# Decoder layer on eight cores: key copies and scores by halves of 64 rows, weight splits moved to GpSimd, a compact folding matrix

**Profile.** The page is one execution under the profiler, slowest core; times in us unless marked ns, Lnnn a source line. Parts: engine busy times, 40 slices in busy tenths (PEclk is TensorE's granted clock), DMA queues, the critical chain, the costliest instruction groups (busy, mean ns, idle before and its releaser), DMA issues.

```text
span 125.2 us, 3339 instructions; the slowest of 8 cores (122.2 to 125.2 us)
## 1 busy us (share of the span) xinstructions
PE 112.5 (90%) x1306; PEld 93.2 (74%) x1306; DVE 87.5 (70%) x237; ACT 70.0 (56%) x140; POOL 31.9 (26%) x60
## 2 busy tenths in 40 slices
PE   7787966999899998979998997999999899999991
PEld 2235855687774864869696887999899799999991
DVE  0566572874669579887989786879869667677751
ACT  4035959977998873356588577343344443434340
POOL 8342547993049320400002000002034200000000
PEclk9999999859999999999999999999999999999999
DMA  3928995000000008200000000000000000100001
GB/s 94 182 52 276 257 312 218 5 0 0 10 0 5 0 5 272 86 5 0 0 5 0 0 0 0 8 0 0 0 0 5 0 0 3 47 0 0 0 0 42
DMA packets 2559, 5.92 MB, mean 47 GB/s; under 512 B 240, under 2 KB 1776, under 8 KB 2160
## 3 DMA queue, kind: packets, MB, share of 16 engines
q1 hardware_dynamic: 2256, 5.25, 13.6%
q10 hardware_dynamic: 288, 0.46, 2.0%
HBM read 5.45 MB, written 0.26 MB: 46 GB/s over the span
## 4 chain that ended last, share of the span: by engine, by line
PE 61%; DMA 13%; DVE 11%; ACT 8%; issue 4%; SPq 1%; ACTq 0%; DVEq 0%
PE bank L1399 10%; PE bank L1118 9%; DMA raw_gate<-gate_in 9%; PE bank L1120 8%; PE bank L1119 8%; DMA proj<-proj_in 4%; PE bank L1124 3%; PE bank L1382 3%; PE bank L1317 3%; PE bank L1136 3%; PE bank L1335 2%; PE bank L1297 2%; DVE negm L852 2%; ACT HMK L538 2%; ACT KB L544 1%
## 5 line engine op out<-in xcount | busy, mean ns | idle before, releaser
L599 ACT ACTIVATE phi<-bank,rt 128x256 f32<-128x256 f32 x34 | 16.1, 473 | 23.7 <-PE bank L1120 23.7
L1399 PE MATMUL bank<-expf,raw_gate 128*128 128x256 f32 x60 | 17.8, 378 | 0.0
L939 DVE SCALAR_TENSOR_TENSOR upm<-bank,rt,phi 128x256 f32<-128x256 f32 x22 | 10.5, 478 | 6.6 <-ACT phi L599 6.6
L1118 PE MATMUL bank<-XTH,GATE 128*128 128x256 f32 x34 | 14.6, 428 | 0.0
L1118 PE MATMUL bank<-XTH,CH 128*128 128x256 f32 x32 | 10.8, 338 | 3.1 <-DVE CL L795 1.8
L804 DVE SCALAR_TENSOR_TENSOR phi<-expf,bank 128x512 f32<-128x512 f32 x11 | 7.4, 683 | 6.2 <-ACT expf L509 4.2
L1136 PE MATMUL bank<-zeros 128*128 128x512 bf16 x31 | 10.2, 462 | 0.9 <-POOL zeros L408 0.9
L852 DVE TENSOR_REDUCE negm<-bank 128x4 f32<-128x512 f32 x16 | 10.3, 683 | 1.0 <-PE bank L1297 0.9
L951 DVE TENSOR_TENSOR expf<-upm,bank 128x256 f32<-128x256 f32 x22 | 9.3, 422 | 2.4 <-PE bank L1382 0.5
L568 ACT ACTIVATE PT<-bank 128x512 f32<-128x512 f32 x16 | 8.7, 599 | 4.0 <-PE bank L1317 3.9
L359 POOL TENSOR_SCALAR veps<-mv 128x2 f32<-128x2 f32 x4 | 0.9, 226 | 39.1 <-DVE mv L765 39.1
(11 more groups left out here) (174 smaller groups left out, 298.2 us busy)
## 6 DMA issues: line engine op xcount, KB each, us to landing
raw_gate<-gate_in SPq DMA_DIRECT2D x1, 1088.0 KB, 11.4
raw_up<-up_in SPq DMA_DIRECT2D x1, 1088.0 KB, 14.1
raw_gate<-down_in SPq DMA_DIRECT2D x1, 1088.0 KB, 5.0
xat<-xat_in SPq DMA_DIRECT2D x1, 775.5 KB, 6.5
X<-x_in SPq DMA_DIRECT2D x2, 128.0 KB, 4.4
proj<-proj_in ACTq DMA_DIRECT2D x1, 256.0 KB, 5.4
ctxT<-ctx_in SPq DMA_DIRECT2D x1, 256.0 KB, 7.6
wqkv<-wqkv_in ACTq DMA_DIRECT2D x1, 192.0 KB, 3.4
```

Source lines behind the costliest of these rows:

```text
L599: act.activation(silu[n % 3], gu_bank[n % 2][:, 0:LW], ACT.Silu, bias=of(rt, RT, "gate_b")[:, u:u + 1]).then_inc(f_s, 1)
L939: dve.scalar_tensor_tensor(out=dst, in0=gu_bank[n % 2][:, LW:2 * LW], scalar=of(rt, RT, "up_b")[:, u:u + 1], in1=silu[n % 3], op0=ALU.add, ...
L1118: pe.matmul(dst, wh, mh, start=start, stop=False)
L1399: pe.matmul(dst, raw_down[:, u, :], hid[n % 4], start=first, stop=last).then_inc(f_d, 1)
```

**Old kernel.**

- time, median of 3 runs: 128.13 us (126.31 to 128.73)
- the profiled execution's own time: 127.34 us
- its span on the slowest core: 125.2 us (all cores: 122.2 to 125.2 us)
- TensorE matmul busy: 112.5 us, 90%
- TensorE weight load busy: 93.2 us, 74%
- VectorE busy: 87.5 us, 70%
- ScalarE busy: 70.0 us, 56%
- GpSimd busy: 31.9 us, 26%
- chain that ended last: TensorE 61%, DMA 13%, VectorE 11%, ScalarE 8%, issue 4%

**Computes.**

```python
x = x + linear_attention(layernorm(x))        # 8 heads of 16, blocks of 32 tokens, features elu(q @ proj) + 1
x = x + cross_attention(layernorm(x), ctx)    # 16 heads of 8, 128 queries x 128 keys, softmax
x = x + experts(layernorm(x))                 # router, best 8 of 32 experts, and one shared expert
# x: (32, 128, 128), ctx: (32, 128, 64), expert width 64
# scores = einsum('bhqd,bhkd->bhqk', qh, kh) * scale; attn = softmax(scores)
```

**Modification.** The masked copies per key group go from four of 128 rows to two; copy `e` keeps head `e` of each half of 64 rows. Every score product becomes one on rows 0 to 63 and one on rows 64 to 127, each into a bank of its own; a bank now holds two heads of both sequences instead of four heads of one. GpSimd does the high parts of the gate and cross weights and all routing weights. The folding matrix is loaded as 132 columns instead of 512 and spread by four ScalarE copies. The centring of the QKV weights is done in three parts, two key buffers are added, `SEL` has its own memory, and there is one warm-up product fewer. The loops written out one by one are the same calls.

```diff
-WARM_UPS = 13
+WARM_UPS = 12
-        KS = [sb(f"KS{i}", [P, CORE_W], F32R) for i in range(2)]
-        KB = [sb(f"KB{i}", [P, LANES * NB, 4, P], F32R) for i in range(XG)]
+        KS = [sb(f"KS{i}", [P, CORE_W], F32R)[:, :] for i in range(2)] + [HC[:, :], ctxT[:, :].bitcast(F32R)]
+        KB = [sb(f"KB{i}", [P, LANES * NB, 2, P], F32R) for i in range(XG)]
+        ROWS = [slice(0, 64), slice(64, P)]
...
+            def cross_weights(i):
+
+                w = CROSS[i]
+                pool.wait_ge(ld_xat, 16)
+                pool.tensor_copy(WXH[:, w], xat[:, w]).then_inc(wx_hi, 1)
+                pool.wait_ge(wx_hi, i + 1)
+                pool.tensor_tensor(WXL[:, w], xat[:, w], WXH[:, w].bitcast(F32), ALU.subtract).then_inc(wx_lo, 1)
+
+            def gate_split_hi(c):
+
+                a, b = CHUNKS[c]
+                pool.wait_ge(ld_raw[0], 16)
+                pool.tensor_copy(GATE[0][:, a:b, :], raw_gate[:, a:b, :]).then_inc(gate_hi, 1)
...
+            cross_weights(0)
             low_biases()
-            cross_weights_lo()
-            for c in range(0, 5):
-                gate_split_lo(c)
...
+            cross_weights(1)
+            cross_weights(2)
+            gate_split_hi(0)
+            gate_split_lo(0)
...
+            gate_split_hi(4)
+            norm_scale(0, 1)
+            gate_split_lo(4)
+            residual_bias(0, 1)
+            gate_split_hi(5)
+            gate_split_lo(5)
+            routing_weights()
+            up_split_hi(0)
             up_split_lo(0)
...
             residual_bias(1, 1)
             norm_scale(1, 1)
+            up_split_hi(1)
+            up_split_lo(1)
...
-                act.dma_start(proj[:, :], proj_in).then_inc(ld_proj, 16)
+                act.dma_start(expf[0][:, 0:NF + 4], proj_in).then_inc(ld_proj, 16)
+
+            def proj_blocks():
+
+                act.wait_ge(ld_proj, 16)
+                for s in range(4):
+                    act.activation(proj[:, s * NF:(s + 1) * NF], proj_rows, ACT.Copy,
+                                   scale=row_mask[:, s:s + 1]).then_inc(p_rows, 1)
...
             features(3)
-            for c in range(0, 4):
-                gate_split_hi(c)
             features(4)
...
-            keys_block(0, 2)
             keys_hi(1)
-            keys_block(0, 3)
...
                 for b in range(NB):
-                    if q >= 1:
-                        pe.wait_ge(b_max, (q - 1) * NB + b + 1)
-                    pe.matmul(by_query_bank[b][:, :], QS[l][:, gi, b * P:(b + 1) * P],
-                              KB[gi][:, l * NB + b, :, :].rearrange("p j k -> p (j k)"),
-                              start=True, stop=True).then_inc(b_s, 1)
+                    for i, rows in enumerate(ROWS):
+                        if q >= 1 and b == 0:
+                            pe.wait_ge(b_max, (q - 1) * 2 + i + 1)
+                        done = pe.matmul(by_query_bank[i][:, b * LW:(b + 1) * LW], QS[l][rows, gi, b * P:(b + 1) * P],
+                                         KB[gi][rows, l * NB + b, :, :].rearrange("p e k -> p (e k)"),
+                                         start=True, stop=True)
+                        if b == NB - 1:
+                            done.then_inc(b_s, 1)
...
-                for b in range(NB):
-                    if q >= 1:
-                        pe.wait_ge(b_exp, (q - 1) * NB + b + 1)
-                    for j in range(4):
-                        last = pe.matmul(by_key_bank[b][:, j * P:(j + 1) * P], KB[gi][:, l * NB + b, j, :],
-                                         QS[l][:, gi, b * P:(b + 1) * P], start=True, stop=True)
-                    last.then_inc(b_st, 1)
+                for c in range(NB * 2):
+                    b, e = divmod(c, 2)
+                    for i, rows in enumerate(ROWS):
+                        if q >= 1 and c == 0:
+                            pe.wait_ge(b_exp, (q - 1) * 2 + i + 1)
+                        done = pe.matmul(by_key_bank[i][:, c * P:(c + 1) * P], KB[gi][rows, l * NB + b, e, :],
+                                         QS[l][rows, gi, b * P:(b + 1) * P], start=True, stop=True)
+                        if c == NB * 2 - 1:
+                            done.then_inc(b_st, 1)
...
             fold_weights(0, 1, 0)
+            fold_weights(1, 0, 0)
             norm_transposed(0, 0)
-            fold_weights(1, 0, 0)
             fold_weights(2, 1, 1)
+            features(0)
             fold_weights(3, 0, 1)
-            features(0)
```

More of the change, by code:

```diff
@@ L59 @@
        "lo_k": (2 * STACK + 4 * D + 2 * XG + 1, 1), "lo_c": (2 * STACK + 4 * D + 2 * XG + 2, 1),
-       "head": (2 * STACK + 4 * D + 2 * XG + 3, 4)}
+       "head": (2 * STACK + 4 * D + 2 * XG + 3, 2)}
 RT = {"wr": (0, E), "br": (E, E), "gate_b": (2 * E, NU), "up_b": (2 * E + NU, NU), "down_b": (2 * E + 2 * NU, 1),
@@ L146, in decoder_layer @@
         expf = [sb(f"expf{i}", [P, 2 * LW])[:, :] for i in range(2)] + [os_flat[:, 0:2 * LW]]
+        proj_rows = expf[0][:, 0:NF]
+        row_mask = expf[0][:, NF:NF + 4]
         phi = [sb(f"phi{i}", [P, 2 * LW])[:, :] for i in range(2)] + [os_flat[:, 2 * LW:4 * LW]]
@@ L182, in decoder_layer @@
         UP = [sb(f"UP{i}", [P, NU, P], F32R) for i in range(2)]
-        SEL = KB[0][:, :, :, :].rearrange("p b j k -> p (b j) k")
+        SEL = sb("SEL", [P, NP, P], F32R)
         WR = [sb(f"WR{i}", [P, E], F32R) for i in range(2)]
@@ L223, in decoder_layer @@
         w_sum = sem("w_sum")
+        p_rows = sem("p_rows")
         w_cent = sem("w_cent")
@@ L321, in weighted_before @@
             return sum(u != SHARED for _, u in STEPS[:n])
+        CROSS = [slice(STACK, 2 * STACK), slice(2 * STACK, 2 * STACK + D), slice(0, STACK)]
         CHUNK = 3
@@ L432, in low_biases, with routing_weights @@
                                    ALU.mult).then_inc(x_bias, 1)
[L434 to L437, removed]
+            def cross_weights(i):
[8 more added lines that the diff above has]
+                pool.tensor_copy(GATE[0][:, a:b, :], raw_gate[:, a:b, :]).then_inc(gate_hi, 1)
+            def routing_weights():
+                pool.wait_ge(ld_rt, 16)
+                pool.tensor_copy(WR[0][:, :], of(rt, RT, "wr")).then_inc(rt_hi, 1)
+                pool.tensor_copy(BD[:, :], of(rt, RT, "bd")).then_inc(rt_hi, 1)
+                pool.wait_ge(rt_hi, 2)
+                pool.tensor_tensor(WR[1][:, :], of(rt, RT, "wr"), WR[0][:, :].bitcast(F32),
+                                   ALU.subtract).then_inc(rt_lo, 1)
+                low = slice(2 * E, 4 * E)
+                pool.wait_ge(rt_lo, 1)
+                pool.tensor_tensor(BD[low, :], of(rt, RT, "bd")[low, :], BD[low, :].bitcast(F32),
+                                   ALU.subtract).then_inc(rt_lo, 1)
+                pool.wait_ge(rt_lo, 2)
             def gate_split_lo(c):
@@ L463, in _ @@
             residual_bias(1, 0)
+            cross_weights(0)
             low_biases()
-            cross_weights_lo()
-            for c in range(0, 5):
-                gate_split_lo(c)
-            for c in range(0, 3):
-                up_split_hi(c)
-            up_split_lo(0)
[L471 to L479, removed]
+            cross_weights(1)
+            cross_weights(2)
+            gate_split_hi(0)
+            gate_split_lo(0)
+            gate_split_hi(1)
+            gate_split_lo(1)
+            gate_split_hi(2)
+            gate_split_lo(2)
+            gate_split_hi(3)
+            gate_split_lo(3)
+            gate_split_hi(4)
[6 more added lines that the diff above has]
+            up_split_hi(0)
+            up_split_lo(0)
             residual_bias(1, 1)
             norm_scale(1, 1)
+            up_split_hi(1)
+            up_split_lo(1)
+            up_split_hi(2)
+            up_split_lo(2)
+            up_split_hi(3)
+            up_split_lo(3)
+            up_split_hi(4)
+            up_split_lo(4)
+            up_split_hi(5)
+            up_split_lo(5)
             norm_scale(0, 2)
@@ L539, in keys_hi, with keys_block @@
                                bias=bkm[:, gi:gi + 1]).then_inc(k_hm, 1)
-            def keys_block(gi, j):
+            def keys_block(gi, e):
                 act.wait_ge(k_split, gi + 1)
-                act.activation(KB[gi][:, :, j, :], KS[gi % 2][:, :].bitcast(F32).rearrange("p (b k) -> p b k", k=P),
-                               ACT.Copy, scale=of(xat, XAT, "head")[:, j:j + 1]).then_inc(kb_done, 1)
+                act.activation(KB[gi][:, :, e, :], KS[gi].bitcast(F32).rearrange("p (b k) -> p b k", k=P),
+                               ACT.Copy, scale=of(xat, XAT, "head")[:, e:e + 1]).then_inc(kb_done, 1)
             def values_x():
@@ L561, in queries_hi, with exp_scores @@
                                scale=of(xat, XAT, "lo_q"), bias=bqm[:, gi:gi + 1]).then_inc(q_hm, 1)
-            def exp_scores(q, b):
-                m = q * NB + b
-                act.wait_ge(b_st, m + 1)
+            def exp_scores(q, i):
+                act.wait_ge(b_st, q * 2 + i + 1)
```

(186 more changed lines are left out.)

**Outcome.** New time over old: 1.0682, so slower.

The changed kernel took 136.10 us (median of 6 runs, 135.15 to 141.27) beside 128.08 us for the kernel before (median of 6, 126.31 to 129.72): ratio 1.0682, 95% interval 1.0515 to 1.0848. The forecast was 122.1 us.

A forecast was written before the change was run, and what follows sets the result against it. What counts is how much earlier the experts' unchanged 34 steps start. Gains of 0.9 + 3.1 + 1.2 + 1.5 = 6.7 us, less 0.7 us, leave 6.0 us: 122.1 us, range 119.0 to 126.0 us.

The forecast's parts named there:

- GpSimd finishes near 59 us, no cost: GpSimd gets about 5 us more work, finishing its splits near 59 us, well before the experts want them: no cost.
- the sum: Gains before the experts: 0.9 + 3.1 + 1.2 + 1.5 = 6.7 us, less 0.7 us for work moved to the next wait.
- The way to a slower kernel: Cross-attention: 64-row products don't overlap, clock at 0.53 for about 12 us, 6 us lost, late GpSimd; 129.5 us; slower 0.06.
- the products: Cross-attention: overlapping 64-row halves would save some 0.8 us in each of eight groups, 6 us; counted 1.5 us, VectorE being busy.
- The wait for the gate weights: ScalarE, 17.4 to 20.51 us: an exponential waits behind gate-weight splits; moving these to GpSimd gains 3.1 us.
- The start: Folding-matrix load at the kernel's start: lands about 2 us earlier, four ScalarE copies give back half; 0.9 us gained.
- start and ScalarE together: Up to 48 us: 0.9 us from the folding matrix, 3.1 us from gate-weight splits, 1.2 us from fewer key copies and clock.

**Why the prediction was wrong.**

**The main cause.** The time rose because the weight splits moved to GpSimd changed when two other things happen. First, the last gate chunk is finished earlier, so the 1088 KB load of the down weights begins at 38 to 40 us instead of 44 to 47 us. On six of eight cores a transfer of instructions, due then, came late: on the slowest core it began only at 42.5 us and ended at 43.5 us, and TensorE stood still for 4.92 us, until 44.8 us (the gap). Second, the splits of the up weights fall beside the second lane's normalisation (48 to 55 us on a core without the gap). They stretch VectorE's work by 1.8 us, TensorE runs dry, and in the traced execution its clock halved for 12 us behind that. Undoing both moves of time, and nothing else, took the kernel from 1.068 to 1.010 times the kernel before (136.1 us beside 128.1 us, and 128.0 us beside 126.8 us).

How it adds up, by the moment at which the first lane's routing weights are transposed and the expert phase is under way: 70.87 us on a core with neither loss (the kernel with both moves undone), 77.63 us on core 0 of the changed kernel (splits of the up weights beside VectorE's work and the low clock, no gap), 84.28 us on its core 4 (the gap besides). That is 6.8 us and another 6.7 us, and the spans follow: 120.4, 127.2 and 133.9 us. In both steps the clock makes the loss bigger: 1.8 us of stretched VectorE work cost 6.8 us, and a 4.92 us gap 6.7 us. The first price varies: with the load held back, one core with the same stretch was at the half clock for only 3.5 us and spanned 123.7 us, and one core of the changed kernel kept the full clock in another execution and spanned 122.0 us.

**"GpSimd finishes near 59 us, no cost" failed.** It was true that the experts never wait for a split: GpSimd was done at 55 us on core 0 and at 62 us on core 4. But the prediction asked only when its results are wanted. It did not ask what GpSimd's work is beside, nor what its earlier end sets off. Both losses come through this step. With only the splits of the up weights moved to an earlier, free stretch of GpSimd the kernel took 132.05 us, and the two cores with neither gap nor low clock spanned 120.7 and 120.9 us. The trace of the kernel before held the warning: there the first lane's two normalisations took 1.28 us beside GpSimd subtractions, and 0.60 us where none ran. The Trainium skill, "SBUF — State Buffer", section "SBUF: two separate sides", says that VectorE and GpSimd share one pair of ports: of a VectorE instruction with two SBUF inputs and a GpSimd one that reads SBUF, the one that starts first has the pair for its whole instruction, and the other "fully blocks". The trace agrees: a low maximum of 8 elements, with two SBUF inputs, began 0.06 us after a GpSimd subtraction of 1.00 us, took 0.97 us and ended with it; alone it took 0.17 us.

**The load of the down weights was not in the sum at all.** Held back to 45 to 51 us, it left no gap on three cores and 1.6 to 2.2 us on five, instead of 2.4 to 6.6 us on six, and the ratio fell from 1.068 to 1.050. Brought forward in the kernel before, to 35 to 38 us, it made gaps of up to 1.6 us on five cores, and that kernel took 2.8% longer. On the ten cores with a gap over 4 us (five of the changed kernel, five with the splits of the up weights moved early) the instruction transfer began within the last 1.0 us of this load.

**The way to a slower kernel was named, with the wrong cause.** The prediction let the clock fall for about 12 us because 64-row products would not overlap and would load TensorE thinly, and put 129.5 us on it. The clock did fall for 12 us on the cores without a gap. But the products overlap (eight by key in 0.64 us instead of 1.05 us), and with the same products, no splits beside them and no gap the clock stayed at 1.00 after 40 us on four of six cores over two kernels; the other two were at half clock for some 3.5 us. Alone in the kernel before the products gained 0.9%, about 1.1 us where 1.5 us was counted, with a dip of the clock from 52 to 56 us on six cores. So in these traces they bring short dips, of some 3.5 us; whether the stretched VectorE work would bring the long dip with products of 128 rows was not run.

**The gains were overcounted as well.** The sum took the slowest core of before for the whole chip. The wait for the gate weights was counted at 3.1 us: the exponential behind it began at 20.5 us on that core, but at 18.1 to 18.5 us on half of the cores, and at 17.8 to 18.4 us in the changed kernel. The start was counted at 0.9 us: the folding matrix landed some 1.5 us earlier, but the first exponential began only about 0.5 us earlier (10.6 to 11.3 us instead of 11.1 to 11.8 us). The first lane's second normalised tokens were transposed at 35.2 to 35.7 us; before, half of the cores had done so at 36.3 to 36.7 us, the slowest at 39.3 us. That is 3.7 us on the slowest core against 5.2 us counted for start and ScalarE together, and about 1 us on the faster half. In the traces a core with neither loss spans 120.4 us, 4.8 us less than the slowest core of before and 1.8 us less than its fastest (122.2 us). Some 2.1 us lie between span and time, so that if all cores were such, an estimate from these rows is 122.5 us, near the forecast 122.1 us. But no run shows it, and the nearness would be luck in part, as most of that gain is cores made even.

**What stays open.** With both moves undone, five of eight cores still had a gap of 1.5 to 2.2 us near 40 us, with no other load running; their spans were 122.4 to 125.2 us, and the slowest core sets the time, 128.0 us. Their instruction transfer began at 39.0 to 39.6 us, on the three other cores at 35.8 to 37.0 us. With GpSimd's and ScalarE's lists back as before, no core had the gap, but on most cores TensorE was also 1 to 2 us later there. Whether GpSimd's longer list or TensorE's faster pace makes that transfer late was not separated. That the q8 packets (the profile's instruction queue) carry TensorE's instructions is inferred from the gaps: all 26 of them, over five kernels, end 1.3 to 1.6 us after such a packet's end. Open too is an early loss: with the splits back on their engines, one or two cores had a mean clock of 0.947 in three of four runs, in the traced one by a half clock from 9 to 20 us; in 26 executions of the kernel before measured beside these runs no core was below 0.973. That kernel kept the new order of the first products and had one warm-up product fewer; neither was undone alone.

**What to carry to other kernels.**

When work moves to an idle engine, look at what it will run beside and what its earlier end releases, not only at when its result is wanted: here a split that nobody waited for stretched VectorE by 1.8 us, and an earlier load held up TensorE's instructions. When TensorE stops with no releaser, look at the packets of the instruction queue and at the loads beside them; here all the gaps fell into the same group of small score products of the linear attention, but whether small products are what makes a stretch liable to it was not tested. Keep GpSimd's work with SBUF operands away from a stretch where VectorE feeds TensorE. Price a hole in TensorE's work with its clock: in the traced execution each cost well above its own length. And read a gain on the fastest core as well as on the slowest: a wait that only some of the cores have says little of the others.

**What was not expected of the hardware.**

- Packets of some 16 KB on an instruction queue come all through the run, and a 1088 KB load can hold one up: beside it the packet began at 42.1 to 43.9 us on five cores, with no load beside it at 35.3 to 39.6 us, and TensorE stood still for up to 6.56 us. The profile calls this "issue", with no releaser.
- The transfer can be late without a load beside it: 38.5 to 39.5 us instead of 35.3 to 36.2 us on five of eight cores, with a gap of 1.6 to 2.2 us.
- After a hole the clock stays at half speed long after TensorE is busy again: on core 0 of the changed kernel TensorE was busy 4.00 of 4 us from 56 to 60 us at a clock of 0.50.
- Early in the kernel the low clock can strike a single core: with the splits back on their engines, one core of eight was at the half clock from 9 to 20 us and spanned 128.4 us, where its neighbours spanned 122.3 and 122.7 us.
